# Attention of a one-layer language model: q's projections in front of each half's slots, maximum scores from slot 12 among v's pieces, and the causal masks of the exponentials' scores added on TensorE

## The chip, the cores and the metric

The kernel runs on 1 core of a Trainium2 chip. The metric is the device time of one execution in microseconds (us), the median of several runs. Engines are called as the profile calls them: PE (TensorE matmul), PEld (TensorE weight load), DVE (VectorE), ACT (ScalarE), POOL (GpSimd), SP (SyncE, which here only issues transfers).

## The reference

Embedding with a low-rank addition, then one attention block and one feed-forward block with rounding to 8 bits. Only the attention matters here, at 2 sequences of 1024 tokens, 512 channels, 16 heads of 32:

```python
qkv = jnp.einsum('btc,fc->btf', x, W_qkv)
q, k, v = jnp.split(qkv, 3, axis=-1)
att = jnp.einsum('bhqd,bhkd->bhqk', q, k) / jnp.sqrt(jnp.float32(D))
causal = jnp.tril(jnp.ones((T, T), dtype=bool))
att = jnp.where(causal[None, None], att, -jnp.inf)
att = jax.nn.softmax(att, axis=-1)
out = jnp.einsum('bhqk,bhkd->bhqd', att, v)
```

## The kernel before

Three blocks follow each other: `prepare` (embedding, layer norm, weights of the feed-forward part), `attend` and `feed`. The change is in `attend` alone.

`attend` works in eight halves: 4 groups of 4 heads, times 2 sequences. While half i is attended, half i + 1 is prepared; the first half is prepared alone (a prologue) and the last is attended alone. Every engine runs the same loop, `turns`: first the pieces in `FIRST`, then 48 slots (12 steps of 4 slots), and in each slot first the attention work of the step, then the pieces of the next half that the table `AT` puts there. Each engine is in order, so the table sets the order of the program on all of them.

The pieces of a half being prepared are, in order: the projections k0, k1, q0, q1, v0, v1 (one for each 512 tokens, 12 matmuls each, L884), the transposes vt0 and vt1 of v (L897), 48 score pieces "s" (one matmul of a query tile with up to 512 keys, L906, of which DVE takes the row maxima, masked at L1062 or unmasked at L1067), and two pieces "m" that transpose the finished maxima (L910). In every other half four "w" pieces transpose the weights of the next group (L891). Each piece takes the next of three PSUM banks `work`; PE waits until the piece three before is read. The tables put k0 and k1 in front, q0 and q1 in slots 0 and 1, v0, v1, vt0, vt1 in slots 6, 9, 12 and 14, and the 48 score pieces evenly in slots 19 to 45; the two m pieces stand in slot 47.

q and k are kept as a rounded part (ACT, L979) and a rest (DVE, L1047). Both are copied by transfers into `q_stack` and `k_stack`, which the score matmuls read: once both k pieces are there, SP issues 4 transfers and POOL 8 (`stack`, L760); once both q pieces are there, SP issues 12. PE's first score piece waits for all three (`stack_in`).

A step of the attention takes 128 keys against up to 512 queries. For two pairs of heads (slots 0 and 1) PE makes transposed scores (L961) in one of two PSUM buffers `scoresT`, ACT takes the exponential (L1012) into `probs`; in slot 2 POOL adds the probabilities to a running sum (L860) and PE multiplies those of the step before by v (`values`, L923). The first 4 steps are for the queries 0 to 511, the other 8 for 512 to 1023. Steps 0 to 3 and 8 to 11 (`DIAGONAL`) hold the causal edge: there DVE adds a mask to 128 columns of the scores between PE and ACT (L1101). The four reciprocals of the denominators (L1095) of a half's last queries run on DVE at slot 0 of the next half, ahead of that slot's mask; those of its first queries in slots 25, 27, 29 and 31. The denominators themselves are four matmuls on PE (L935), for the last queries of a half right after the next half's `FIRST`, for the first queries in slot 23.

Of the kernel before, what the change touches and what calls it, by code (L numbers as in the profile page):

```python
# [29 lines left out]
ALU = mybir.AluOpType  # L30
# [4 lines left out]
BF16 = mybir.dt.bfloat16  # L35
# [3 lines left out]
P = 128  # L39
# [4 lines left out]
H, HD = 16, 32  # L44
# [11 lines left out]
NC = S // C  # L56
# [8 lines left out]
def build(nc, x, tok_w, lora_a, lora_b, w_qkv, w_out, w_gate, w_up, w_down, up_idx, down_idx, out):  # L65
# [7 lines left out]
    with ExitStack() as top:  # L73
# [29 lines left out]
        with ExitStack() as ctx:  # L103
            attend(nc, ctx, identf, identb, onesf, xT, w_rows, w_qkv_groups, attnT_dram, feed_loads)
# [4 lines left out]
def allocators(nc, ctx, block):  # L109

    def sb(name, shape, dt=F32):
        return ctx.enter_context(nc.sbuf_tensor(f"{block}_{name}", shape, dt))

    def ps(name, shape, dt=F32):
        return ctx.enter_context(nc.psum_tensor(f"{block}_{name}", shape, dt))

    def sem(name):
        return ctx.enter_context(nc.semaphore(f"{block}_{name}"))

    return sb, ps, sem  # L120


def later(n, k):

    return not isinstance(n, int) or n >= k
# [437 lines left out]
def attend(nc, ctx, identf, identb, onesf, xT, w_rows, w_qkv, attnT_dram, feed_loads):  # L563
# [6 lines left out]
    sb, ps, sem = allocators(nc, ctx, "attn")  # L570
# [4 lines left out]
    q_stack = [sb(f"q_stack{u}", [P, GH, S], F32R) for u in range(2)]  # L575
# [9 lines left out]
    attnT = sb("attnT", [P, 2, C])  # L585
    go = sb("go", [P, 1])
    mask_keys = sb("mask_keys", [P, C], BF16)
    mask_queries = sb("mask_queries", [P, P])

    scoresT = [ps(f"scoresT{u}", [P, 2, C]) for u in range(2)]  # L590
    outT = ps("outT", [P, C])
# [13 lines left out]
    neg_max_made = sem("neg_max_made")  # L605
    max_rows_in = [sem(f"max_rows_in{u}") for u in range(2)]
    scoresT_made = sem("scoresT_made")
    scoresT_masked = sem("scoresT_masked")
    probs_made = sem("probs_made")
    values_made = sem("values_made")  # L610
    probs_added = sem("probs_added")
# [5 lines left out]

    STACKED = [("q", (0, 1, 2)), ("k", (0,)), ("k", (1, 2))]
    RQ = 4
    Q_SLOTS = [0, 1]  # L620
    V_SLOTS = [6, 9, 12, 14]
    FIRST_SCORES = 19

    STEPS = [(c, j, max(c * C, j * P), (c + 1) * C - max(c * C, j * P))
             for c in range(NC) for j in range((c + 1) * C // P)]
    NS = len(STEPS)
    DIAGONAL = [j * P >= c * C for c, j, _, _ in STEPS]
    ND = sum(DIAGONAL)


    SCORES = [(h, t, k0, min(C, (t + 1) * P - k0)) for h in range(GH) for t in range(QT)
# [1 line left out]
    MAKE_V = [(y, c) for y in ("k", "q", "v", "vt") for c in range(NC)]  # L633
# [7 lines left out]


    SLOTS = 4
    FIRST = MAKE_V[:NC]

    def slots(weights):

        at = [[] for _ in range(NS * SLOTS)]
        for slot, piece in zip(Q_SLOTS + V_SLOTS, MAKE_V[NC:]):
            at[slot].append(piece)  # L650
        if weights:
            for n, piece in enumerate(WEIGHTS):
                at[V_SLOTS[-1] + 1 + n].append(piece)
        for n in range(NSC):
            at[FIRST_SCORES + n * (NS * SLOTS - 2 - FIRST_SCORES) // NSC].append(("s", n))
        at[-1] += MAKE_MAX[NSC:]
        return at
# [25 lines left out]
    block = ctx.enter_context(nc.Block())  # L683

    def stacked(i, b, k):

        return (i - b) * (8 * GH * len(STACKED[k][1])) + 16 * GH * len(STACKED[k][1])
# [13 lines left out]
    def count(i, piece):  # L701
        NUMBER[i, piece] = len(NUMBER)
# [3 lines left out]
    for before, now, ahead, weights in halves():  # L706
        if ahead is not None:
            for piece in FIRST:
                count(ahead[0], piece)
# [15 lines left out]
    def turns(eng, prepare, attend_slot, finish, finish_slot):  # L725
# [3 lines left out]
        for before, now, ahead, weights in halves():  # L729
            if ahead is not None:  # L730
                for piece in FIRST:
                    prepare(*ahead, piece, NUMBER[ahead[0], piece])
# [136 lines left out]
    def _(pe):  # L869
# [72 lines left out]
        def attend_slot(i, b, g, s, slot):  # L942
            if s == NS:
                values(i, b, NS - 1)
                return
            if (s, slot) == ONES_AT:
                denominators(i, 0)
            c, j, q0, nq = STEPS[s]
            if slot >= 2:
                if s >= 1 and slot == 2:  # L950
                    values(i, b, s - 1)
                return
            hp = slot
            if s == 0 and hp == 0:
                pe.wait_ge(max_rows_in[b], (i - b) * 16 + 32)
            if later(i, 1) or s >= 1:

                pe.wait_ge(probs_made, i * 2 * NS + max(2 * s + hp - 1, 0))
            for h2 in range(2):
                h = hp * 2 + h2  # L960
                mm = pe.matmul(scoresT[hp][:, h2, 0:nq], k_stack[b][0:3 * HD + 2, h, j * P:(j + 1) * P],  # L961
                               q_stack[b][0:3 * HD + 2, h, q0:q0 + nq], start=True, stop=True)
            mm.then_inc(scoresT_made, 1)

        turns(pe, prepare, attend_slot, finish, 0)

    @block.scalar
    def _(act):
        def prepare(i, b, g, piece, n):
            kind, c = piece  # L970
            u = n % NB
            if kind in "qk":
                y = "qk".index(kind)
                act.wait_ge(work_made, n + 1)
                if c == 0 and later(i, 1):

                    for k in ((0,), (1, 2))[y]:
                        act.wait_ge(stack_in[1 - b][k], stacked(i - 1, 1 - b, k))
                act.activation(qk[:, y, 0, c * C:(c + 1) * C], work[u][:, :], ACT.Copy).then_inc(qk_hi, 1)  # L979
            elif kind == "w":  # L980
                act.wait_ge(work_made, n + 1)
                act.activation(w[:, :, 0, c, :], work[u][:, 0:3 * P].rearrange("p (y c) -> p y c", c=P),
                               ACT.Copy).then_inc(w_hi, 1)
            elif kind == "v":
                act.wait_ge(work_made, n + 1)
                if c == 0:
                    for k in (1, 2):
                        act.wait_ge(stack_in[b][k], stacked(i, b, k))
                act.activation(vT[:, c * C:(c + 1) * C], work[u][:, :], ACT.Copy
                               ).then_inc(work_free[u], 1)  # L990
            elif kind == "vt":
                act.wait_ge(work_made, n + 1)
                act.activation(v[b][:, 4 * c:4 * c + 4, :],
                               work[u][:, :].rearrange("p (t d) -> p t d", d=P), ACT.Copy
                               ).then_inc(work_free[u], 1)

        def attend_slot(i, b, g, s, slot):
            if s < NS and slot < 2:
                c, j, q0, nq = STEPS[s]
                hp = slot  # L1000
                if DIAGONAL[s]:
                    act.wait_ge(scoresT_masked, i * 2 * ND + 2 * sum(DIAGONAL[:s]) + hp + 1)
                else:
                    act.wait_ge(scoresT_made, i * 2 * NS + 2 * s + hp + 1)
                user, ago = slot_user(s)
                if ago == 0 or later(i, 1):
                    if STEPS[user][1] == 0:
                        act.wait_ge(work_made, NUMBER[i - ago, ("d", STEPS[user][0])] + 1)
                    else:
                        act.wait_ge(values_made, (i - ago) * NS + user + 1)  # L1010
                        act.wait_ge(probs_added, (i - ago) * NA + ADDS[user])
                act.activation(probs[:, PROBS_SLOT[s], hp * 2:hp * 2 + 2, 0:nq], scoresT[hp][:, :, 0:nq],  # L1012
                               ACT.Exp, scale=SM_SCALE).then_inc(probs_made, 1)
            if (s, slot) == OUT_AT:
                copy_out(i, 0)
            if (s, slot) == DENOM_AT:
                copy_denom(i, 0)
            if s == NS:
                copy_out(i, NC - 1)

        def copy_out(i, c):
            act.wait_ge(values_made, i * NS + LAST_STEP[c] + 1)
            if later(i, 1) or c > 0:
                act.wait_ge(attn_made, i * NC + c)
            act.activation(out_copy[:, :], outT[:, :], ACT.Copy).then_inc(out_copied, 1)  # L1025

        def copy_denom(i, c):
            n = NUMBER[i, ("d", c)]
            act.wait_ge(work_made, n + 1)
            if later(i, 1) or c > 0:  # L1030
                act.wait_ge(attn_made, i * NC + c)
            act.activation(rdenom[:, :], work[n % NB][:, :], ACT.Copy).then_inc(work_free[n % NB], 1)  # L1032

        def finish(i, b, g):
            copy_denom(i, NC - 1)

        turns(act, prepare, attend_slot, finish, 0)

    @block.vector
    def _(dve):  # L1040
# [54 lines left out]
            dve.reciprocal(rdenom[:, cols], rdenom[:, cols]).then_inc(rdenom_made, 1)  # L1095

        def attend_slot(i, b, g, s, slot):
            if s < NS and slot < 2 and DIAGONAL[s]:
                dve.wait_ge(scoresT_made, i * 2 * NS + 2 * s + slot + 1)
                block = scoresT[slot][:, :, 0:P]  # L1100
                dve.tensor_tensor(block, block, mask_queries[:, :].unsqueeze(1).to_broadcast([P, 2, P]), ALU.add  # L1101
                                  ).then_inc(scoresT_masked, 1)
            if slot in (1, 3):
                k = (s - DENOM_AT[0] - 1) * 2 + slot // 2
                if 0 <= k < RQ:
                    reciprocals(i, 0, k)
# [417 lines left out]
```

## Time and profile before

| what | us |
|---|---|
| median of 3 runs | 996.21 |
| lowest and highest run | 988.01, 1002.54 |
| the profiled execution | 988.3 |
| its span | 986.5 |
| PE busy | 751.1 |
| DVE busy | 682.1 |
| POOL busy | 541.4 |
| ACT busy | 415.9 |

The span runs from the first to the last instruction; 1.8 us of the execution lie around it. The mean granted clock of TensorE is 0.919 of full speed. Busy shares are over the whole program; `attend` runs from about 160 to 735 us.

### The profile page before, as it was taken

Reading aid. Unit: us, or ns where it says so; the run is one execution under the profiler, and the core shown is the slowest. Engines: PE = TensorE matmul, PEld = TensorE weight load, DVE = VectorE, ACT = ScalarE, POOL = GpSimd, SP = SyncE. Lnnn points to the kernel's source line nnn. Section 1 sums busy time; section 2 is a strip of 40 time slices with the busy share of each in tenths; the row PEclk is TensorE's granted clock in tenths of the full one; section 3 lists DMA queues with packets and bytes.
Section 4 is the critical chain, followed back from the end, with each engine's and each line's share of the span. In section 5 each row is a group of like instructions: output and inputs, shape, how many; then the busy total and the mean of one; then the engine's idle time right before and its main releaser. Section 6 shows DMA issues by size and latency. Waiting matters only on the chain. (4 is left out here: it accounts for less than half of the span.)

```text
span 986.5 us, 11463 instructions
## 1 busy us (share of the span) xinstructions
PE 751.1 (76%) x3670; PEld 429.8 (44%) x3685; DVE 682.1 (69%) x1412; ACT 415.9 (42%) x613; POOL 541.4 (55%) x383
## 2 busy tenths in 40 slices
PE   2554555788889898898888898986727889888864
PEld 0222224556455465464554554643214445544431
DVE  3999994372965836738649467495213999999993
ACT  2333332105425235235153352543414677777753
POOL 3968854104746727647549385584741256555542
PEclk9999999859989789799899998997759899999996
DMA  6334452506023042050150320660004111120000
GB/s 194 86 99 142 141 171 76 128 2 160 0 58 94 11 119 54 12 131 9 30 154 12 78 63 13 168 263 8 12 27 144 43 57 52 54 65 22 23 21 33
DMA packets 43822, 74.70 MB, mean 76 GB/s; under 512 B 9453, under 2 KB 20871, under 8 KB 43639
## 3 DMA queue, kind: packets, MB, share of 16 engines
q1 hardware_dynamic: 38375, 59.85, 20.5%
q0 software_dynamic: 5392, 14.16, 5.7%
q8 instruction: 29, 0.48, 0.2%
q14 instruction: 26, 0.21, 0.1%
HBM read 31.63 MB, written 16.92 MB: 49 GB/s over the span
## 5 line engine op out<-in xcount | busy, mean ns | idle before, releaser
L860 POOL TENSOR_TENSOR attn_probs<-attn_probs 128x2048 f32<-128x2048 f32 (+3 forms) x80 | 259.6, 3244 | 128.4 <-ACT attn_probs L1012 73.6
L1012 ACT ACTIVATE attn_probs<-attn_scoresT 128x1024 f32<-128x1024 f32 (+1 forms) x192 | 149.6, 811 | 194.6 <-DVE attn_scoresT L1101 139.7
L906 PE MATMUL attn_work<-attn_k_stack,attn_q_stack 96*128 96x512 f32 (+3 forms) x384 | 143.9, 441 | 29.2 <-DVE attn_part_max L1062 13.0
L884 PE MATMUL attn_work<-xT,attn_w 128*128 128x512 f32 x576 | 150.8, 417 | 1.3 <-DVE attn_w L1052 1.3
L1062 DVE CUSTOM_DVE_ANT_0 attn_work<-attn_work,attn_mask_keys 128x128 f32<-128x128 f32 (+3 forms) x256 | 122.0, 499 | 26.5 <-PE attn_work L906 26.1
L884 PEld LDWEIGHTS attn_work<-xT,attn_w 128*128 128x128 f32 x576 | 115.1, 203 | 34.9 <-issue 9.8
L906 PEld LDWEIGHTS attn_work<-attn_k_stack,attn_q_stack 96*128 96x128 f32 x384 | 77.3, 207 | 119.6 <-DVE attn_part_max L1062 47.8
L961 PE MATMUL attn_scoresT<-attn_q_stack,attn_k_stack 98*128 98x512 f32 (+3 forms) x384 | 107.6, 374 | 20.7 <-ACT attn_probs L1012 19.8
L1453 PE MATMUL feed_gu<-xT,feed_xT 128*128 128x352 bf16 x512 | 84.1, 319 | 24.9 <-DVE feed_gu_sb L1357 24.9
L1101 DVE TENSOR_TENSOR attn_scoresT<-attn_scoresT,attn_mask_queries 128x256 f32<-128x256 f32 x128 | 54.2, 434 | 65.3 <-PE attn_scoresT L961 65.2
L923 PE MATMUL attn_outT<-attn_probs,attn_v 128*32 128x512 f32 (+3 forms) x768 | 91.3, 552 | 5.8 <-ACT attn_out_copy L1025 3.3
L1067 DVE TENSOR_REDUCE attn_part_max<-attn_work 128x1 f32<-128x512 f32 x128 | 86.8, 678 | 12.4 <-PE attn_work L906 12.0
L961 PEld LDWEIGHTS attn_scoresT<-attn_q_stack,attn_k_stack 98*128 98x128 f32 x384 | 67.4, 199 | 53.1 <-ACT attn_probs L1012 34.1
L1047 DVE TENSOR_TENSOR attn_qk<-attn_work,attn_qk 128x512 fp32r<-128x512 f32 x32 | 22.1, 691 | 84.4 <-ACT attn_qk L979 84.4
L1095 DVE RECIPROCAL attn_rdenom<-attn_rdenom 128x128 f32<-128x128 f32 x64 | 57.0, 925 | 25.5 <-ACT attn_rdenom L1032 25.5
L1453 PEld LDWEIGHTS feed_gu<-xT,feed_xT 128*128 128x128 bf16 x512 | 48.8, 99 | 58.3 <-DVE feed_gu_sb L1357 32.8
L531 PE MATMUL prep_lora<-prep_lb,prep_lrowT 16*128 16x512 f32 x32 | 33.1, 1136 | 47.2 <-ACT prep_lrowT L486 47.2
L838 POOL TENSOR_TENSOR attn_go<-onesf 128x1 f32<-128x1 f32 x8 | 1.5, 192 | 113.9 <-DVE attn_qk L1047 113.9
L1442 PE MATMUL feed_proj<-feed_woT,feed_attn_in 128*128 128x512 f32 x128 | 58.7, 601 | 1.6 <-DVE feed_h L1372 0.9
L1357 DVE SCALAR_TENSOR_TENSOR feed_gu_sb<-feed_gu,feed_x_scale,xT 128x1408 f32<-128x1408 f32 x32 | 53.7, 1677 | 4.8 <-PE feed_gu L1453 4.8
L979 ACT ACTIVATE attn_qk<-attn_work 128x512 fp32r<-128x512 f32 x32 | 19.1, 596 | 85.1 <-PE attn_work L884 85.1
L341 POOL TENSOR_TENSOR prep_rounded<-prep_scaled,prep_magic 128x512 bf16<-128x512 f32 (+1 forms) x26 | 40.6, 1561 | 11.8 <-DVE prep_scaled L403 11.2
(115 smaller groups left out, 1156.6 us busy)
## 6 DMA issues: line engine op xcount, KB each, us to landing
attn_q_stack<-attn_qk SPq DMA_DIRECT2D x96, 128.0 KB, 2.5
attn_k_stack<-attn_qk POOLq DMA_DIRECT2D x64, 128.0 KB, 4.7
h_scratch<-prep_hid SPq DMA_DIRECT2D x16, 256.0 KB, 2.1
attn_k_stack<-attn_qk SPq DMA_DIRECT2D x32, 128.0 KB, 3.9
attnT_scratch<-attn_attnT SPq DMA_DIRECT2D x16, 256.0 KB, 2.6
feed_attn_in<-attnT_scratch SPq DMA_DIRECT2D x16, 256.0 KB, 2.8
feed_h_in<-h_scratch SPq DMA_DIRECT2D x16, 256.0 KB, 3.1
out_dram<-feed_y SPq DMA_DIRECT2D x16, 256.0 KB, 2.0
```

The costliest lines, as they stand in the source:

```text
L860: pool.tensor_tensor(sums_at(s), sums_at(s), probs[:, PROBS_SLOT[s], :, 0:nq], ALU.add).then_inc(probs_added, 1)
L884: mm = pe.matmul(bank[:, :], w[:, y, wp, kc, :], xT[:, xp, kc, b * S + c * C:b * S + (c + 1) * C], start=(m == 0 and kc == 0), stop=(m == ...
L906: mm = pe.matmul(bank[:, 0:nk], q_stack[b][0:3 * HD, h, t * P:(t + 1) * P], k_stack[b][0:3 * HD, h, k0:k0 + nk], start=True, stop=True)
L923: mm = pe.matmul(outT[h * HD:(h + 1) * HD, q0 - c * C:q0 - c * C + nq], v[b][:, j, h * HD:(h + 1) * HD], probs[:, PROBS_SLOT[s], h, 0:nq], ...
L961: mm = pe.matmul(scoresT[hp][:, h2, 0:nq], k_stack[b][0:3 * HD + 2, h, j * P:(j + 1) * P], q_stack[b][0:3 * HD + 2, h, q0:q0 + nq], start= ...
L1012: act.activation(probs[:, PROBS_SLOT[s], hp * 2:hp * 2 + 2, 0:nq], scoresT[hp][:, :, 0:nq], ACT.Exp, scale=SM_SCALE).then_inc(probs_made, 1)
L1062: dve.tensor_tensor_reduce(out=work[u][:, 0:nk], in0=work[u][:, 0:nk], in1=mask_keys[:, C - nk:C], scale=-1.0, scalar=3.0e38, op0=ALU.add, ...
L1067: dve.tensor_reduce(part_max[:, k0 // C, h, t:t + 1], work[u][:, 0:nk], AX_X, ALU.max, negate=True).then_inc(work_free[u], 1)
L1095: dve.reciprocal(rdenom[:, cols], rdenom[:, cols]).then_inc(rdenom_made, 1)
L1101: dve.tensor_tensor(block, block, mask_queries[:, :].unsqueeze(1).to_broadcast([P, 2, P]), ALU.add).then_inc(scoresT_masked, 1)
L1442: mm = pe.matmul(proj[:, :], attn_in[:, u, k, :], woT[:, k, :], start=(k == 0), stop=(k == KC - 1))
L1453: mm = pe.matmul(gu[:, k, 0:GC], xT[:, m % 2, kc, :], wguT[:, kc, begin:begin + GC], start=(kc == 0), stop=(kc == KC - 1))
```

## The change

Two numbers lists and one slice move pieces, and the masks of the diagonal steps change engine:

```diff
-    mask_queries = sb("mask_queries", [P, P])
+    mask_queries = sb("mask_queries", [P, P], BF16)
...
-    Q_SLOTS = [0, 1]
-    V_SLOTS = [6, 9, 12, 14]
-    FIRST_SCORES = 19
+    V_SLOTS = [16, 23, 30, 34]
+    FIRST_SCORES = 12
...
-    FIRST = MAKE_V[:NC]
+    FIRST = MAKE_V[:2 * NC]
...
-        for slot, piece in zip(Q_SLOTS + V_SLOTS, MAKE_V[NC:]):
+        for slot, piece in zip(V_SLOTS, MAKE_V[2 * NC:]):
...
                 mm = pe.matmul(scoresT[hp][:, h2, 0:nq], k_stack[b][0:3 * HD + 2, h, j * P:(j + 1) * P],
-                               q_stack[b][0:3 * HD + 2, h, q0:q0 + nq], start=True, stop=True)
+                               q_stack[b][0:3 * HD + 2, h, q0:q0 + nq], start=True, stop=not DIAGONAL[s])
+                if DIAGONAL[s]:
+                    mm = pe.matmul(scoresT[hp][:, h2, 0:P], identb[:, :], mask_queries[:, :],
+                                   start=False, stop=True)
...
-                if DIAGONAL[s]:
-                    act.wait_ge(scoresT_masked, i * 2 * ND + 2 * sum(DIAGONAL[:s]) + hp + 1)
-                else:
-                    act.wait_ge(scoresT_made, i * 2 * NS + 2 * s + hp + 1)
+                act.wait_ge(scoresT_made, i * 2 * NS + 2 * s + hp + 1)
...
-            if s < NS and slot < 2 and DIAGONAL[s]:
-                dve.wait_ge(scoresT_made, i * 2 * NS + 2 * s + slot + 1)
-                block = scoresT[slot][:, :, 0:P]
-                dve.tensor_tensor(block, block, mask_queries[:, :].unsqueeze(1).to_broadcast([P, 2, P]), ALU.add
-                                  ).then_inc(scoresT_masked, 1)
```

The w pieces, which follow the last of `V_SLOTS`, go from slots 15 to 18 to slots 35 to 38, and the loads of the feed-forward weights, which SP issues at piece vt0 of the last half, from slot 12 to slot 30.

PE, from the maxima's second transpose (attn_work1) of the first half on, before. L884 is a projection, in attn_work the three banks in turn; L961 are the exponentials' scores, L923 the product with v:

```order
L910 MATMUL attn_work1<-identf,attn_neg_max_parts 32x128
L884 MATMUL attn_work2<-xT,attn_w 128x512 x12
L884 MATMUL attn_work0<-xT,attn_w 128x512 x12
L961 MATMUL attn_scoresT0<-attn_q_stack0,attn_k_stack0 128x512 x2
L884 MATMUL attn_work1<-xT,attn_w 128x512 x12
L961 MATMUL attn_scoresT1<-attn_q_stack0,attn_k_stack0 128x512 x2
L884 MATMUL attn_work2<-xT,attn_w 128x512 x12
L961 MATMUL attn_scoresT0<-attn_q_stack0,attn_k_stack0 128x384 x2
L961 MATMUL attn_scoresT1<-attn_q_stack0,attn_k_stack0 128x384 x2
L923 MATMUL attn_outT<-attn_probs,attn_v0 32x512 x4
L884 MATMUL attn_work0<-xT,attn_w 128x512 x12
L961 MATMUL attn_scoresT0<-attn_q_stack0,attn_k_stack0 128x256 x2
```

The same place on PE after the change (L881 is the projection, L958 the scores, L961 now the mask's matmul):

```order
L907 MATMUL attn_work1<-identf,attn_neg_max_parts 32x128
L881 MATMUL attn_work2<-xT,attn_w 128x512 x12
L881 MATMUL attn_work0<-xT,attn_w 128x512 x12
L881 MATMUL attn_work1<-xT,attn_w 128x512 x12
L881 MATMUL attn_work2<-xT,attn_w 128x512 x12
L958 MATMUL attn_scoresT0<-attn_q_stack0,attn_k_stack0 128x512
L961 MATMUL attn_scoresT0<-attn_mask_queries,identb 128x128
L958 MATMUL attn_scoresT0<-attn_q_stack0,attn_k_stack0 128x512
L961 MATMUL attn_scoresT0<-attn_mask_queries,identb 128x128
L958 MATMUL attn_scoresT1<-attn_q_stack0,attn_k_stack0 128x512
L961 MATMUL attn_scoresT1<-attn_mask_queries,identb 128x128
```

Four projections now stand in a row, and each score matmul of a diagonal step has a mask's matmul behind it; steps 0 to 2 have no projection between them.

PE around the start of the score pieces of the same half, before (the last v transpose, then a w piece, step 4, and the first score pieces of the next half, L906 with k_stack1):

```order
L897 MATMUL attn_work0<-identf,attn_qk 128x128 x4
L891 MATMUL attn_work1<-identf,w_rows 128x128 x3
L961 MATMUL attn_scoresT0<-attn_q_stack0,attn_k_stack0 128x512 x2
L891 MATMUL attn_work2<-identf,w_rows 128x128 x3
L961 MATMUL attn_scoresT1<-attn_q_stack0,attn_k_stack0 128x512 x2
L891 MATMUL attn_work0<-identf,w_rows 128x128 x3
L923 MATMUL attn_outT<-attn_probs,attn_v0 32x128 x4
L891 MATMUL attn_work1<-identf,w_rows 128x128 x3
L906 MATMUL attn_work2<-attn_k_stack1,attn_q_stack1 128x128
L906 MATMUL attn_work0<-attn_k_stack1,attn_q_stack1 128x256
```

And after, from slot 12 (step 3) to v0 in slot 16 (the score pieces are L903):

```order
L958 MATMUL attn_scoresT0<-attn_q_stack0,attn_k_stack0 128x128
L961 MATMUL attn_scoresT0<-attn_mask_queries,identb 128x128
L903 MATMUL attn_work0<-attn_k_stack1,attn_q_stack1 128x128
L903 MATMUL attn_work1<-attn_k_stack1,attn_q_stack1 128x256
L958 MATMUL attn_scoresT1<-attn_q_stack0,attn_k_stack0 128x128
...
L903 MATMUL attn_work1<-attn_k_stack1,attn_q_stack1 128x512
L903 MATMUL attn_work2<-attn_k_stack1,attn_q_stack1 128x128
L958 MATMUL attn_scoresT0<-attn_q_stack0,attn_k_stack0 128x512 x2
L881 MATMUL attn_work0<-xT,attn_w 128x512 x12
```

The first score piece, which waits for the stacks, stood behind all projections and v's transposes and now stands ahead of v0, v1, vt0, vt1 and the w pieces.

PE in the prologue, where nothing is attended yet, before:

```order
L891 MATMUL attn_work<-identf,w_rows 128x128 x12
L884 MATMUL attn_work<-xT,attn_w 128x512 x72
L897 MATMUL attn_work<-identf,attn_qk 128x128 x8
L906 MATMUL attn_work<-attn_k_stack,attn_q_stack 128x128
L906 MATMUL attn_work<-attn_k_stack,attn_q_stack 128x256
```

and after:

```order
L888 MATMUL attn_work<-identf,w_rows 128x128 x12
L881 MATMUL attn_work<-xT,attn_w 128x512 x48
L903 MATMUL attn_work<-attn_k_stack,attn_q_stack 128x128
L903 MATMUL attn_work<-attn_k_stack,attn_q_stack 128x256
L903 MATMUL attn_work<-attn_k_stack,attn_q_stack 128x384
L903 MATMUL attn_work<-attn_k_stack,attn_q_stack 128x512 x2
L903 MATMUL attn_work<-attn_k_stack,attn_q_stack 128x128
L881 MATMUL attn_work<-xT,attn_w 128x512 x12
```

Of the 72 projection matmuls 48 stay ahead of the first score piece; the 24 of v stand among the score pieces.

## Rows read from the trace of the kernel before

**Rows 1.** The page, part 1: busy time, share of the span, instructions.

```profile
PE 751.1 (76%) x3670; PEld 429.8 (44%) x3685; DVE 682.1 (69%) x1412; ACT 415.9 (42%) x613; POOL 541.4 (55%) x383
```

**Rows 2.** The timeline of POOL: where k transfers are let go, the second and the eighth time.

```profile
224.66 0.19 POOL L838 TENSOR_TENSOR attn_go<-onesf 128x1 f32<-128x1 f32 x1 [47.58 <-DVE attn_qk L1047]
...
619.58 0.19 POOL L838 TENSOR_TENSOR attn_go<-onesf 128x1 f32<-128x1 f32 x1 [11.16 <-DVE attn_qk L1047]
```

**Rows 3.** Windows: busy time (instructions) of each engine, granted clock, DMA share.

```profile
575.21:605.99 30.78, 27.40 (x144) 14.05 (x140) 28.74 (x89) 13.10 (x17) 24.59 (x8) 1.00 0.03 9
610.16:618.00 7.84, 7.84 (x30) 6.05 (x27) 0.69 (x1) 1.19 (x2) 0.00 (x0) 0.70 0.03 6
...
189.25:215.00 25.75, 23.66 (x48) 13.41 (x48) 24.36 (x80) 0.00 (x0) 0.00 (x0) 0.50 0.00 0
```

**Rows 4.** The timeline of PE, one half: start, us, line, idle before and releaser.

```profile
554.03 1.06 PE L935 MATMUL attn_work<-attn_probs,onesf 128*32 128x512 f32 x8
...
555.60 2.91 PE L884 MATMUL attn_work<-xT,attn_w 128*128 128x512 f32 x12
...
571.77 0.44 PE L961 MATMUL attn_scoresT<-attn_q_stack,attn_k_stack 98*128 98x128 f32 x2
572.04 0.62 PE L897 MATMUL attn_work<-identf,attn_qk 128*128 128x128 f32 x4
...
572.77 0.64 PE L923 MATMUL attn_outT<-attn_probs,attn_v 128*32 128x256 f32 x8
...
573.75 1.17 PE L961 MATMUL attn_scoresT<-attn_q_stack,attn_k_stack 98*128 98x512 f32 x4
574.85 0.42 PE L923 MATMUL attn_outT<-attn_probs,attn_v 128*32 128x128 f32 x8
575.21 0.49 PE L906 MATMUL attn_work<-attn_k_stack,attn_q_stack 96*128 96x128 f32 x2
...
605.35 0.64 PE L923 MATMUL attn_outT<-attn_probs,attn_v 128*32 128x256 f32 x8
609.06 0.58 PE L910 MATMUL attn_work<-identf,attn_neg_max_parts 128*32 128x128 f32 x2 [3.07 <-DVE attn_neg_max_parts L1080]
609.57 0.66 PE L923 MATMUL attn_outT<-attn_probs,attn_v 128*32 128x128 f32 x8
610.16 7.90 PE L884 MATMUL attn_work<-xT,attn_w 128*128 128x512 f32 x24
```

**Rows 5.** The timeline of SP, and of its q transfers the time to landing.

```profile
564.49 7.73 SPq L760 DMA_DIRECT2D attn_q_stack<-attn_qk  x12
...
attn_q_stack<-attn_qk SPq DMA_DIRECT2D x12, 128.0 KB, 2.4
```

**Rows 6.** The timeline of PE, the prologue and the last half.

```profile
165.30 16.60 PE L884 MATMUL attn_work<-xT,attn_w 128*128 128x512 f32 x72 [1.26 <-DVE attn_w L1052]
...
189.25 2.40 PE L906 MATMUL attn_work<-attn_k_stack,attn_q_stack 96*128 96x128 f32 x6 [4.41 <-issue]
...
676.80 1.21 PE L961 MATMUL attn_scoresT<-attn_q_stack,attn_k_stack 98*128 98x512 f32 x4 [0.95 <-DMA attn_q_stack<-attn_max_rows]
...
687.13 0.83 PE L961 MATMUL attn_scoresT<-attn_q_stack,attn_k_stack 98*128 98x128 f32 x4
```

**Rows 7.** The timeline of DVE: a q rest in the prologue, reciprocals of the last half.

```profile
177.13 0.69 DVE L1047 TENSOR_TENSOR attn_qk<-attn_work,attn_qk 128x512 fp32r<-128x512 f32 x1 [2.03 <-ACT attn_qk L979]
...
676.54 3.39 DVE L1095 RECIPROCAL attn_rdenom<-attn_rdenom 128x128 f32<-128x128 f32 x4 [2.57 <-ACT attn_rdenom L1032]
```

**Rows 8.** The timeline of PE: bf16 matmuls of 128x128, in the feed and the prepare block.

```profile
898.38 0.78 PE L1470 MATMUL feed_turned<-identb,feed_t_rounded 128*128 128x128 bf16 x11
...
148.28 0.63 PE L519 MATMUL prep_wturned<-identb,prep_rounded 128*128 128x128 bf16 x4
```

**Rows 9.** Groups of one half (548 to 614): busy, mean ns, idle before.

```profile
L906 PE MATMUL attn_work<-attn_k_stack,attn_q_stack 96*128 96x512 f32 (+3 forms) x48 | 16.6, 401 | 3.0 <-DVE attn_part_max L1062 1.8 <-DVE attn_part_max L1067 1.0
...
L1101 DVE TENSOR_TENSOR attn_scoresT<-attn_scoresT,attn_mask_queries 128x256 f32<-128x256 f32 x16 | 6.8, 435 | 6.6 <-PE attn_scoresT L961 6.6
```

More of the change, by code:

```diff
@@ L607, in attend @@
     scoresT_made = sem("scoresT_made")
-    scoresT_masked = sem("scoresT_masked")
     probs_made = sem("probs_made")
@@ L627, in attend @@
     DIAGONAL = [j * P >= c * C for c, j, _, _ in STEPS]
-    ND = sum(DIAGONAL)
     SCORES = [(h, t, k0, min(C, (t + 1) * P - k0)) for h in range(GH) for t in range(QT)
```

## The prediction

> **What bounds the kernel now.** I read the page's busy times first: PE is the busiest engine, with 751 us of 986, and DVE comes next with 682 [rows 1]. Such shares mix three blocks, so the second view was one half of the attention. POOL lets its k transfers go once a half: between the second time, 224.66, and the last, 619.58, lie six halves, 65.8 us each [rows 2].
>
> The third view is the timeline of PE, which splits one half's period into five stretches [rows 4]:
> - the maxima's transposes and one product, 609.06 to 610.16: 1.1 us
> - k0 and k1 in front, 24 matmuls: 7.9 us
> - the head, from the denominators at 554.03 to the first score piece at 575.21: 21.2 us, with q, v, their transposes and steps 0 to 4
> - the scoring, 575.21 to 605.99: 30.8 us
> - PE's wait for DVE's last maxima: 3.1 us
>
> The sum is 64.1; the halves that also transpose weights (w) run longer. In the head PE is full. In the scoring the window shows DVE at 28.74 of 30.78 us and PE at 27.40 [rows 3]: DVE sets that pace, and PE's idle time ahead of L906 is put down to DVE [rows 9]. So the bound alternates: PE, then DVE. The change moves PE work into the stretch that DVE bounds, and takes masks off DVE. The question is whether PE still fits there.
>
> **Part 1: q in front, nothing among steps 0 to 2.** The front grows by 24 matmuls. Twelve take 2.91 us in a dense stream [rows 4], so it is 7.9 + 5.8 = 13.7 us.
>
> The head then ends at slot 12, where the first score piece waits for the stacks, and everything that PE has yet to do is queued behind it. When can it go? In the prologue the fourth projection ends at 165.30 + 48 x 0.231 = 176.4 [rows 6], and DVE's q rest is done at 177.82 [rows 7]: 1.4 us. Then SP issues 12 transfers, which takes it 7.73 us, and the last lands 2.4 us after its issue [rows 5]: with 0.1 for the start, 10.2 us. In the prologue it was 189.25 - 177.82 = 11.4 [rows 6]. So the score piece starts 11.6 to 12.8 us after the last projection; I take 12.1. Before, this chain lay under v's projections and cost nothing.
>
> PE on its own would be there earlier. In the last half, which has no pieces, step 0 starts at 676.80 and step 3 at 687.13, 10.3 us [rows 6]; some 2.3 of it is a mask that stood behind 3.39 us of reciprocals on DVE [rows 7] and now doesn't. With 1.06 for the denominators that is 9 us. PE waits about 3 us for transfers, a new stall, once a half.
>
> Front and head come to 13.7 + 12.1 = 25.8 us against 29.1: a gain of 3.3.
>
> **Part 2: the scoring takes in the rest.** It keeps PE's 27.4 us and takes in, by rows 4: v0 and v1, 5.8; vt0 and vt1, 1.3; the scores of step 3 (two records of about 0.44), 0.9, and of step 4, 1.2; two products, 0.64 + 0.42. That is 10.2. The w pieces were in the stretch before and remain in the half; they cancel.
>
> **Part 3: the masks.** Step 3 and steps 8 to 11 put 20 mask matmuls into the scoring. No row shows one. Eleven bf16 matmuls of this size take 0.78 us in a dense stream, 0.07 each; four of them take 0.63, 0.16 each [rows 8]. I take 0.1, nearer to the dense stream, and get 2.0 us (1.4 to 3.2). The other 12 lie in the head under the wait for transfers and cost nothing. The Trainium skill (TensorE: Matmul & The Clock Gate, "Wait — 56ns, not 53.3ns?") has 55.6 ns from start to start for 128 columns. An estimate from that page is 1.1 us for the 20, where the rows give 2.0; it would take 6 us off the total.
>
> DVE loses 16 masks of 0.435 us in a half [rows 9], 6.8 us, of which 7 or 8 were in the scoring. Without them its work there is about 26 us. It was the bound; now it isn't, so this alone buys nothing more.
>
> PE's work in the scoring is 27.4 + 10.2 + 2.0 = 39.6 us. From below: L906's records hold 16.6 us for 48 matmuls, which in a dense stream of 0.243 would be 11.7 [rows 9]; if all 4.9 were waiting, it is 34.7, and with the cheapest masks 34.1. From above: masks at 0.16 add 1.2, and the steps where DVE also has two reciprocals add up to 2.6: 43.4. I take 39.0, since some of those records is waiting. The three banks give DVE and PE little to run apart, so I don't go lower. Against 30.8 the scoring loses 8.2.
>
> **The sum.** The period becomes 1.1 + 13.7 + 12.1 + 39.0 + 3.1 = 69.0 against 64.1: 4.9 us longer, seven times, 34 us.
>
> The prologue: its first score piece waits for the transfers as before, until 189.25, but v's 24 matmuls and the transposes now come after it. The stretch of the score pieces ran 25.75 us with DVE at 24.36 and PE at 23.66, at a granted clock of 0.50 (1.2 GHz) [rows 3]. PE has no room there at that clock. Two bursts of 2.9 us, less what DVE has left in two banks (some 1.05), cost 3.7; all of v's work at half the clock costs over 10. I take +5.
>
> The last half has only the masks changed. Its first exponential goes about 2.3 us sooner (above); -2.5, between -5 and 0, since POOL's sums set the later steps.
>
> Together 34 + 5 - 2.5 = +36.5. The profiled execution took 988.3 (span 986.5), the median is 996.2: the runs scatter by 14 us, and the profiled one is near the lowest. On the profile's own basis the result is 1024.8, on the median's 1032.7. I forecast the median: 1033 us.
>
> **The rivals.**
> 1. *The clock falls too.* The new stall and the thin steps 0 to 2 let TensorE fall to 1.2 GHz, and the first score pieces and v0 run slow. For it: after the 3.1 us wait the 24 matmuls in front take 7.9 us, not 5.8, with a mean clock of 0.70 [rows 3, 4]. Against it: the head keeps PE some two thirds busy. Price: once more 2.1 us a half, 15 us: 1048. The same page of the Trainium skill ("What's actually happening") says that the throttled clock is the default and activity releases it; the window at 0.70 agrees, and it speaks against this change.
> 2. *PE packs better.* Where L906's records are mostly waiting, the scoring takes 36.3 (between 34.1 and 39): 66.3 a period, +2.2, 15 us; with the prologue at 3.7 and the last half, +17: 1013, within 2%.
> 3. *The other side: the stretches even out.* DVE's load is now spread and 7 masks lighter; were PE to slip its added work into its idle 3.4 us and the stretched records, the scoring would stay at about 31.5, the pace of DVE. The period would be 61.5, -2.6, 18 us; with +1 and -2.5, 976, 2% faster. It decides at 34.1 us of scoring, the lower bound above, below which the period is shorter than now. The dense stream speaks against it.
> 4. *The early start does not bite*: the head takes PE longer than the transfers, and there is no stall. Then the head is PE's own 12 us and the time is the forecast's.
>
> **How the numbers follow.** Forecast (with rival 4) 0.50, the clock 0.21, better packing 0.20, evening out 0.05, some other new wait (SP's loads of the feed weights now stand at slot 30, closer to the maxima's transfers) 0.04. A measurement of this kernel tells about 2% from no change, here 20 us. Slower by over 2% are the forecast but for its low end, the clock and the last: 0.73. Within 2%: 0.22. Faster: 0.05. The range goes from 998, which leaves out the evening out and a part of the packing, to 1062, the scoring at 43.4 or the clock with a dearer prologue. Of the likeliest case alone it is 1020 to 1050.
>
> **What would show it.** In the profile after: four projections in 13 to 14 us; then an idle of about 3 us ahead of the first L903 of each half, with transfers of q_stack as releaser, 12 us after the last projection; 36 to 42 us from there to the wait for the maxima, with PE over 90% busy and DVE below 80%; mask matmuls at 0.07 to 0.16 of PE's time each; a period near 70. No idle there and a period below 64 would prove me wrong, and so would a scoring stretch at which DVE is still above 90%.

## The result, and the profile after

The changed kernel is slower: 1042.7 us as the median of 4 runs against 997.8 for the kernel before, ratio 1.046 (95% interval 1.038 to 1.055). The forecast was 1033, in a range of 998 to 1062. The profiled execution has a span of 1040.4 us, where before's had 986.5.

The page of the profile after, parts 1 and 5, answers to [rows 1] and [rows 9]; the columns are as there:

```profile
PE 784.9 (75%) x3941; PEld 454.5 (44%) x3941; DVE 644.9 (62%) x1284; ACT 422.5 (41%) x613; POOL 540.9 (52%) x383
...
L903 PE MATMUL attn_work<-attn_k_stack,attn_q_stack 96*128 96x512 f32 (+3 forms) x384 | 146.6, 439 | 67.8 <-DMA attn_q_stack<-attn_qk 35.9
L1059 DVE CUSTOM_DVE_ANT_0 attn_work<-attn_work,attn_mask_keys 128x128 f32<-128x128 f32 (+3 forms) x256 | 123.0, 500 | 107.4 <-PE attn_work L903 105.9
```

DVE is 37 us less busy, since the masks are gone, and idles 107 us ahead of its masked maxima, nearly all of it until PE delivers; in the kernel before that was 26.5 us. PE idles 68 us ahead of the score pieces, over half of it put down to the q transfers.

The timeline of PE over a half without w pieces answers to [rows 4]:

```profile
587.06 0.58 PE L907 MATMUL attn_work<-identf,attn_neg_max_parts 128*32 128x128 f32 x2 [1.61 <-DVE attn_neg_max_parts L1077]
...
588.16 12.15 PE L881 MATMUL attn_work<-xT,attn_w 128*128 128x512 f32 x48
600.24 1.07 PE L932 MATMUL attn_work<-attn_probs,onesf 128*32 128x512 f32 x8
...
612.96 0.77 PE L903 MATMUL attn_work<-attn_k_stack,attn_q_stack 96*128 96x128 f32 x2 [4.52 <-issue]
...
617.77 4.42 PE L881 MATMUL attn_work<-xT,attn_w 128*128 128x512 f32 x12
...
629.15 3.01 PE L881 MATMUL attn_work<-xT,attn_w 128*128 128x512 f32 x12
...
657.54 0.39 PE L907 MATMUL attn_work<-identf,attn_neg_max_parts 128*32 128x128 f32 x2 [3.54 <-DVE attn_neg_max_parts L1077]
```

The rows show the front (48 matmuls), the head to 612.96 with a wait of 4.52 us at its end, scoring to 654.0, wait for the maxima. v0, the first large piece after the wait, takes 4.42 us for 12 matmuls where v1 takes 3.01. The SP queue and the windows of the same half (busy time and instructions of PE, PEld, DVE, ACT, POOL; granted clock; DMA) give the reasons; they answer to [rows 5] and [rows 3]:

```profile
601.77 8.19 SPq L757 DMA_DIRECT2D attn_q_stack<-attn_qk  x12
```

```profile
613.00:617.00 4.00, 4.00 (x19) 2.67 (x20) 1.85 (x7) 0.38 (x1) 1.36 (x2) 0.50 0.00 0
617.00:622.00 5.00, 5.00 (x15) 3.95 (x15) 1.08 (x5) 1.02 (x1) 0.00 (x0) 0.60 0.00 0
...
612.96:653.99 41.03, 39.60 (x212) 23.31 (x212) 27.65 (x83) 16.86 (x23) 24.71 (x9) 0.90 0.02 7
```

SP is done issuing at 609.96, and the last transfer lands some 3 us later, at 612.87, 0.1 us ahead of the score piece: the wait is for the transfers, though the row says "issue". After it the clock is 0.50, TensorE's lower level of 1.2 GHz, for over 4 us. Over the scoring PE is busy 39.60 of 41.03 us and DVE 27.65, where it was 27.40 and 28.74 of 30.78.

In a half with w pieces the wait is longer. The timelines of PE and SP there, and its DMA issues (count, KB each, us to landing):

```profile
396.63 0.77 PE L903 MATMUL attn_work<-attn_k_stack,attn_q_stack 96*128 96x128 f32 x2 [6.72 <-DMA attn_q_stack<-attn_qk]
```

```profile
381.19 0.59 SPq L766 DMA_DIRECT2D w_rows<-in_L_attn_W_qkv_dram  x1
383.23 8.60 SPq L757 DMA_DIRECT2D attn_q_stack<-attn_qk  x12
```

```profile
attn_q_stack<-attn_qk SPq DMA_DIRECT2D x12, 128.0 KB, 5.7
w_rows<-in_L_attn_W_qkv_dram SPq DMA_DIRECT2D x1, 768.0 KB, 11.0
```

The load of the next weights stands in SP's queue just ahead of the q transfers, which then land 5.7 us after issue, not 2.4. It stood ahead of them before too, but 5.4 us ahead (360.10 and 365.52) and not 2.0, and they landed 2.9 us after issue.

By the starts of the maxima's transposes (L910, after L907), the prologue ends at 225.3, not 215.9: 9.5 us. The seven halves with a preparation take 501.7, not 457.1: 44.6 us, 6.4 each. What follows takes 313.4 and 313.5, so the last half is as it was. Together 54 us, the difference of the spans. The medians differ by 45: the profiled execution of the kernel before was near its fastest, so spans and periods show the loss some 9 us larger than the runs do. Its four periods without w scatter from 62.9 to 65.6 us, with mean granted clocks of 0.97 to 0.89, so a difference of less than 1 us between two single traces says little.

### The profile page after: what moved, and what is told of

The parts are those of the page before. It is cut to its first block and busy times, and to the rows that moved or that the text cites. A ratio compares the mean times of both kernels' runs of the same rounds, so it can differ in the third digit from the quotient of the medians.

```text
span 1040.4 us, 11862 instructions
## 1 busy us (share of the span) xinstructions
PE 784.9 (75%) x3941; PEld 454.5 (44%) x3941; DVE 644.9 (62%) x1284; ACT 422.5 (41%) x613; POOL 540.9 (52%) x383
## 5 line engine op out<-in xcount | busy, mean ns | idle before, releaser
L903 PE MATMUL attn_work<-attn_k_stack,attn_q_stack 96*128 96x512 f32 (+3 forms) x384 | 146.6, 439 | 67.8 <-DMA attn_q_stack<-attn_qk 35.9
L881 PE MATMUL attn_work<-xT,attn_w 128*128 128x512 f32 x576 | 155.7, 432 | 1.5 <-DVE attn_w L1049 1.3
L881 PEld LDWEIGHTS attn_work<-xT,attn_w 128*128 128x128 f32 x576 | 121.7, 214 | 37.4 <-issue 9.3
L958 PE MATMUL attn_scoresT<-attn_q_stack,attn_k_stack 98*128 98x512 f32 (+3 forms) x384 | 130.3, 416 | 9.4 <-ACT attn_probs L1009 6.8
L903 PEld LDWEIGHTS attn_work<-attn_k_stack,attn_q_stack 96*128 96x128 f32 x384 | 75.6, 211 | 129.4 <-issue 82.0
L1064 DVE TENSOR_REDUCE attn_part_max<-attn_work 128x1 f32<-128x512 f32 x128 | 87.7, 685 | 64.5 <-PE attn_work L903 63.7
L958 PEld LDWEIGHTS attn_scoresT<-attn_q_stack,attn_k_stack 98*128 98x128 f32 x384 | 80.2, 216 | 43.8 <-ACT attn_probs L1009 29.8
L961 PE MATMUL attn_scoresT<-attn_mask_queries,identb 128*128 128x128 bf16 x256 | 61.6, 244 | 0.0
L1474 PE MATMUL feed_down<-xT,feed_tT 128*128 128x512 bf16 x176 | 44.9, 408 | 5.4 <-ACT feed_tT L1291 5.4
```

What stands on the lines that cost most here:

```text
L881: mm = pe.matmul(bank[:, :], w[:, y, wp, kc, :], xT[:, xp, kc, b * S + c * C:b * S + (c + 1) * C], start=(m == 0 and kc == 0), stop=(m == ...
L903: mm = pe.matmul(bank[:, 0:nk], q_stack[b][0:3 * HD, h, t * P:(t + 1) * P], k_stack[b][0:3 * HD, h, k0:k0 + nk], start=True, stop=True)
L961: mm = pe.matmul(scoresT[hp][:, h2, 0:P], identb[:, :], mask_queries[:, :], start=False, stop=True)
L1064: dve.tensor_reduce(part_max[:, k0 // C, h, t:t + 1], work[u][:, 0:nk], AX_X, ALU.max, negate=True).then_inc(work_free[u], 1)
```

## The experiments

Ten kernels ran, each against the kernel before on the same chip. In this table, "with w" is the mean period of the three halves that also transpose weights, "without w" that of the other four, both in the profiled execution; "prologue" is the start of the first L910 or its like.

| run | ratio (95% interval) | prologue | with w | without w |
|---|---|---|---|---|
| before | 1 | 215.9 | 67.2 | 63.8 |
| after | 1.046 (1.038, 1.055) | 225.3 | 73.9 | 70.0 |
| e1_masks_pe | 0.989 (0.984, 0.995) | 217.5 | 67.7 | 62.5 |
| e2_order_only | 1.063 (1.057, 1.070) | 223.3 | 78.3 | 70.0 |
| e3_v0_slot10 | 1.033 (1.026, 1.040) | 222.2 | 73.6 | 65.9 |
| e4_filler | 1.040 (1.034, 1.046) | 224.5 | 75.0 | 67.4 |
| e5_w_load_last | 1.039 (1.036, 1.042) | 224.9 | 71.5 | 69.7 |
| e6_q_front_only | 0.983 (0.978, 0.987) | 218.0 | 66.1 | 62.5 |
| e7_v_early | 1.000 (0.997, 1.004) | 217.1 | 67.8 | 63.7 |
| e8_double_masks | 1.049 (1.044, 1.054) | 226.2 | 75.1 | 69.9 |
| e9_v_late_19 | 1.011 (1.003, 1.018) | 223.0 | 70.7 | 64.2 |
| e10_q_front_17 | 0.998 (0.995, 1.000) | 217.3 | 69.0 | 63.0 |

**Masks alone (e1) and order alone (e2).** e1 is the kernel before with the mask parts of the change; e2 is the changed order with the masks left on DVE.

> The kernel before with only the masks moved to TensorE; pieces in their old slots. Theory A (the order is what costs, a mask matmul costs 0.1 us or less of PE's time): the scoring stretch is bound by DVE, which loses 7 masks of about 0.37 us there, so it shortens by 2 to 2.6 us in each of seven halves and the last half by some 2 us; ratio to before 0.98 to 0.99. Rival B (the mask matmuls are what costs: 256 records of 0.24 us, 61.6 us of PE's time, on the path): slower than before, ratio 1.03 to 1.06.

> The changed kernel's order of pieces with the masks left on DVE. Theory A: nearly all of the loss is there, as PE's added work in the scoring and the wait for the transfers don't come from the masks: ratio to before 1.035 to 1.05. Rival B (the masks' matmuls cost): ratio 1.00 to 1.02.

The masks on TensorE make the kernel 1.1% faster; the order alone makes it 6.3% slower. The rival with dear mask matmuls is out.

The gain of e1 is not where theory A put it. Its scoring takes 30.9 to 31.0 us in three of the four halves without w, against 30.8 [rows 3]; what shrinks is PE's wait for the maxima, from 3.07 us [rows 4] to 1.60 in all seven halves, 10 us together. The timeline of PE in e1:

```profile
604.92 0.27 PE L909 MATMUL attn_work<-identf,attn_neg_max_parts 128*32 128x128 f32 x1 [1.60 <-DVE attn_neg_max_parts L1079]
```

About half of it is that DVE starts the last operations 0.6 us after PE is done, not 1.3. The other half is the first of them, 0.43 us instead of 1.18; the last section says why.

e2 lies above what I expected: with the order changed, the masks on TensorE win back 1.7%, more than in the old order, and all of it in the halves with w (78.3 to 73.9). There the scoring of e2 has PE busy 43.03 of 47.50 us at a clock of 0.86, against 40.89 of 43.60 at 0.93 in the changed kernel:

```profile
399.80:447.30 47.50, 43.03 (x206) 24.72 (x206) 33.09 (x96) 18.71 (x27) 29.47 (x10) 0.86 0.03 12
```

```profile
396.60:440.20 43.60, 40.89 (x224) 23.87 (x224) 29.79 (x87) 19.09 (x27) 26.85 (x9) 0.93 0.02 7
```

(The first window is e2's, the second the changed kernel's; columns as above.) More waiting and a lower clock go together here; which came first these runs don't tell.

In the halves without w, e2's period is the changed kernel's, 70.0 us, but PE waits elsewhere: 4.39 us ahead of step 1 for the exponentials of step 0, whose masks stand behind the reciprocals on DVE, and 0 to 0.4 us for the transfers. The head is as long, 12.6 to 13.4 us, as in rival 4 of the prediction. The scoring then runs at the upper clock in three of the four, in 37.8 to 38.0 us.

**The price of a mask matmul (e8).** Each is issued twice:

```diff
                 if DIAGONAL[s]:
+                    pe.matmul(scoresT[hp][:, h2, 0:P], identb[:, :], mask_queries[:, :],
+                              start=False, stop=False)
                     mm = pe.matmul(scoresT[hp][:, h2, 0:P], identb[:, :], mask_queries[:, :],
```

> The changed kernel with each mask matmul issued twice (the masked scores are twice as far below, their exponential is 0 all the same): 256 matmuls more, 20 of 32 in each scoring. Theory A (0.07 to 0.16 us each where PE is full, nothing where it waits): 10 to 22 us more than the changed kernel, ratio to before 1.056 to 1.068. Rival B (each costs its record of 0.24 us): 50 to 60 us more, ratio 1.10.

Twice the matmuls cost 0.3%, about 3 us of the medians and 5.4 of the spans, and the intervals overlap: less than either theory said. The timelines of PE in the changed kernel and in e8 show why:

```profile
601.24 0.49 PE L958 MATMUL attn_scoresT<-attn_q_stack,attn_k_stack 98*128 98x512 f32 x1
601.58 0.23 PE L961 MATMUL attn_scoresT<-attn_mask_queries,identb 128*128 128x128 bf16 x1
601.61 0.48 PE L958 MATMUL attn_scoresT<-attn_q_stack,attn_k_stack 98*128 98x512 f32 x1
```

```profile
605.59 0.48 PE L958 MATMUL attn_scoresT<-attn_q_stack,attn_k_stack 98*128 98x512 f32 x1
605.90 0.23 PE L961 MATMUL attn_scoresT<-attn_mask_queries,identb 128*128 128x128 bf16 x1
605.97 0.22 PE L963 MATMUL attn_scoresT<-attn_mask_queries,identb 128*128 128x128 bf16 x1
606.00 0.48 PE L958 MATMUL attn_scoresT<-attn_q_stack,attn_k_stack 98*128 98x512 f32 x1
```

A record is 0.23 us long, but from one score matmul to the next it is 0.37 us with one mask and 0.41 with two: the second costs 0.04. Without a mask it is 0.24 [rows 4], so the first costs about 0.12. Over all such pairs at the upper clock the medians are 0.24, 0.36 and 0.42, so a second costs 0.06.

**The wait for the transfers (e3, e4, e5).** e3 puts v0 in slot 10 (`V_SLOTS = [10, 23, 30, 34]`). e4 adds work whose result is overwritten:

```diff
                 if c == 0:
...
+                    for kc in range(12):
+                        pe.matmul(bank[:, :], w[:, 0, 0, kc % KC, :], xT[:, 0, kc % KC, b * S:b * S + C],
+                                  start=True, stop=True)
                     for k in range(3):
                         pe.wait_ge(stack_in[b][k], stacked(i, b, k))
```

e5 moves the call of `load_w` in SP's `prepare` from piece q0 to behind the q transfers of q1.

> The changed kernel with v0 in slot 10, ahead of the first score piece, instead of slot 16. Theory A: v0's 12 matmuls (2.9 us, 4.4 at the low clock) run in the 4.5 us in which PE waits for the q transfers, and leave the scoring, so each half loses 3 to 4.5 us and the prologue some 3: 24 to 34 us less than the changed kernel, ratio to before 1.01 to 1.02. Rival C (the time is set by the sum of PE's work or by DVE, and the wait only moves): within 8 us of the changed kernel, ratio 1.04 to 1.05.

> The changed kernel with 12 projection matmuls more, whose result is overwritten, ahead of each half's wait for the stacks: more work for PE, all of it in the wait. Theory A with a fall of the clock: the wait stays (its end is set by the transfers) but the clock is at its upper level after it: v0 in slot 16 takes 2.9 us and not 4.4, each half gains 1.5 to 2.5 us, the prologue 2 to 6; ratio to before 1.03 to 1.037. Without a fall of the clock that matters: unchanged, 1.046. Rival D (PE would not really be idle there): the 12 matmuls add 2.9 us a half, ratio 1.065.

> The changed kernel with the load of the next group's weights (768 KB) issued by SP behind the 12 q transfers instead of ahead of them. Theory A (in the three halves that have this load it shares the DMA engines with the q transfers, and with q in front that now ends PE's wait, 6.7 to 8.9 us there against 4.5 in the others): the wait falls to about 4.5 us in those three halves, 7 to 12 us less in all, ratio to before 1.033 to 1.039. Rival (the longer wait has another reason, as the w pieces or the masks): unchanged, 1.046.

e3 gains 1.3% on the changed kernel, less than expected: in halves without w 4.1 us each, in those with w 0.3, where a wait of 4.2 to 5.9 us remained. e4 is the telling one: with 12 matmuls more in each half it is no slower than the changed kernel. The ratio is 0.6% lower, but the intervals overlap, so the argument rests on the traces: the periods without w are 2.6 us shorter, and v0 runs at full pace there. Its timeline of PE, with the added matmuls at L902:

```profile
605.20 3.01 PE L902 MATMUL attn_work<-xT,attn_w 128*128 128x512 f32 x12
609.65 0.50 PE L906 MATMUL attn_work<-attn_k_stack,attn_q_stack 96*128 96x128 f32 x2 [1.44 <-DMA attn_q_stack<-attn_qk]
...
612.55 3.03 PE L881 MATMUL attn_work<-xT,attn_w 128*128 128x512 f32 x12
```

The window of its scoring:

```profile
609.65:647.38 37.73, 36.24 (x212) 20.73 (x212) 27.59 (x83) 16.87 (x23) 25.06 (x9) 1.00 0.02 7
```

The head did not grow, so PE was idle there; v0 takes 3.03 us, not 4.42, and the scoring 37.73, not 41.03. The clock is a price of its own: 2.6 us in each of the four halves without w. In those with w it won nothing (75.0 against 73.9): the filler left a wait of 4.5 to 6.2 us there.

e5 behaves as expected: in the halves with w the wait goes from 6.7 to 4.50 us (of its timeline of PE, the row that answers to 396.63 above), and their period falls by 2.4 us, 7 in all; the others' falls by 0.3.

```profile
392.64 0.77 PE L903 MATMUL attn_work<-attn_k_stack,attn_q_stack 96*128 96x128 f32 x2 [4.50 <-issue]
```

**The order taken apart (e6, e9, e7, e10).** All have the masks on TensorE and q in front, and differ in two lines, here e6's against the changed kernel:

```diff
-    V_SLOTS = [16, 23, 30, 34]
-    FIRST_SCORES = 12
+    V_SLOTS = [6, 9, 12, 14]
+    FIRST_SCORES = 19
```

e9 keeps the changed kernel's V_SLOTS with scores from slot 19; e7 has V_SLOTS 2, 5, 8, 10 and scores from 15; e10 is e6 with scores from 17.

> The kernel before with the masks on TensorE and q's projections in front; v, w and the score pieces in their old slots (6, 9, 12, 14 and from 19). Theory A (what costs is that v stands behind the first score piece): front and head together stay at 29 us, as v's work lies under the transfers; ratio to before 0.985 to 0.997, like the masks alone (0.989). Rival (q in front itself costs, as the exponentials start 6 us later and POOL's sums with them): ratio 1.01 to 1.03.

> The changed kernel with the score pieces from slot 19 again, v's pieces left late (16, 23, 30, 34). Theory A has two parts, and this run parts them. No wait for the transfers is expected (slot 19 comes some 15 us after the last projection, the stacks 12), so what is left over the run with q in front alone (0.9825) is the price of v's work among the score pieces: PE then has some 34 us in a stretch that DVE ends in 31, and it comes in bursts; 3 to 4 us a half: ratio 1.003 to 1.012. Rival (the early score pieces and the wait cost little, v's place is all): above 1.035.

> Masks on TensorE, q in front, v's pieces early in slots 2, 5, 8, 10, the w pieces from 11, score pieces from slot 15. Theory A: no idle of more than 1 us ahead of the first score piece, since v's 5.8 us and 1.3 of transposes lie under the transfers; the score pieces have four slots more, so DVE's stretch is less tight; ratio to before 0.97 to 0.99. Rival (PE is already full and the earlier start gives nothing): 0.989 as with the masks alone, or above.

> Masks on TensorE, q in front, v in its old slots (6, 9, 12, 14), score pieces from slot 17 instead of 19. DVE ends the scoring of the run with q in front alone; two slots more for it, after the stacks are there (12 us after the last projection, slot 17 comes at 15 or more), could give 0 to 1.5 us a half: ratio 0.970 to 0.983. Rival (with less haste on DVE its last maxima meet POOL's sums, as in the run with v early, where the wait for the maxima was 3.4 us and not 1.6): 0.985 to 0.995.

e6 is the fastest of all, 1.7% under the kernel before: q in front costs nothing while v's projections still lie over the transfers. With v late (e9) the ratio rises by 0.028, within what I expected, and with the scores from slot 12 besides, the changed kernel, by another 0.036. The even 3 to 4 us a half that I gave for e9 didn't come, so its agreement is partly luck: the halves without w lose 1.7 us, those with w 4.6, and the prologue 5.0. In the halves with w the first score piece does wait for transfers, 1.4 to 2.8 us, and the scoring runs at a granted clock of 0.84 to 0.92. The windows of the scoring in e6 and in e9:

```profile
573.00:603.00 30.00, 25.83 (x148) 12.69 (x146) 26.80 (x81) 11.24 (x15) 26.57 (x8) 1.00 0.03 9
```

```profile
593.57:628.10 34.53, 31.83 (x180) 17.24 (x176) 27.36 (x83) 15.40 (x21) 25.70 (x9) 1.00 0.02 9
```

In e6 DVE and POOL are fullest; in e9 PE is, though it still idles 2.7 us in the stretch. That its work comes in bursts which three banks don't smooth is my reading; no run varied the banks.

e7 and e10 missed: more slots for the score pieces gave nothing or lost. In e10 the halves with w are the slow ones (69.0 against 66.1 in e6); in e7 the wait for the maxima is 3.4 us, not 1.6, the rival that e10's text names. Why e10's halves with w lose 3 us stays open; their scoring takes 35.4 to 36.1 us at a granted clock of 0.90 to 0.91, against 33.0 at 0.95 in e6.

## Why the prediction was right, and where its sizes were off

- **The sign and the mechanism** held. The order costs (e2), as PE's work moves into the stretch that DVE had bounded (e9, +2.8%) and the early score piece waits for the transfers with all of PE's queue behind it (e9 to the changed kernel, +3.6%, which includes the steps that move from the head into the scoring). The forecast's +36.5 us stands against 45 by the medians.
- **Front, 13.7 us**: its 48 matmuls took 12.15, as less of it ran at the lower clock. The 7.9 for 24 matmuls I had read from the half after the one of [rows 4], whose own period is 62.9 us (546.13 to 609.06), not the 64.1 of my sum.
- **Head, 12.1 us**: 12.6 to 13.2 in halves without w, with a wait of 4.4 to 5.0, not 3. In the second and third half with w it was 14.9 and 15.6. There the sum left out the weights' load, which now stands close ahead of the q transfers, 2.4 us a half by e5.
- **Scoring, 39.0 us**: 40.0 to 41.0, and 43.2 to 44.7 with w. That PE was busy 39.60, just what I had worked out, is luck: my 39.6 was for the upper clock, and at that clock e4 shows PE busy 36.24 in 37.73 us. So PE packs better than I forecast, as in rival 2 (36.3), and the clock falls too, as in rival 1. I gave the two as alternatives; both happened, against each other. e4 puts the clock's price at 2.6 us a half, where I had 2.1.
- **The w pieces "cancel"**: not by stretch, but in the period they do. Before, the head of the second and third half with w took 22.9 us against 21.2, 1.7 more; now the scoring takes about 3 more, 43.6 against 40.0 to 41.0. But the wait for the maxima is 1.6 us in these halves and 3.5 in the others. Once the weights' load is out of the way (e5), a half with w is 1.8 us longer than one without, where it was 3.4 before.
- **Masks, 0.1 us each**: by their place in the stream 0.12 for the first and 0.04 for a second. "This alone buys nothing more" was wrong for the new order (e2 to the changed kernel, -1.7%); in the old one it buys 1.1% (e1), in the wait for the maxima, which the sum left at 3.1 us. In the changed kernel that wait is 1.6 or 3.5.
- **Prologue, +5 us**: +9.5. I took the case near the full clock, but the window ran at 0.60, and v0's 12 matmuls took 4.60 us in it, after a wait of 12.88. Some of the 9.5 isn't the order's: with the masks alone (e1) the prologue ends 1.6 us later than in the kernel before, with the order alone (e2) 7.4 later.

```profile
191.63 2.40 PE L903 MATMUL attn_work<-attn_k_stack,attn_q_stack 96*128 96x128 f32 x6 [12.88 <-DMA attn_q_stack<-attn_qk]
194.31 4.60 PE L881 MATMUL attn_work<-xT,attn_w 128*128 128x512 f32 x12 [0.27 <-DVE attn_part_max L1059]
...
189.00:200.00 11.00, 7.76 (x22) 5.62 (x22) 3.63 (x13) 0.60 (x1) 0.00 (x0) 0.60 0.10 19
```

- **Last half, -2.5 us**: nothing, though its first exponential came 1.6 us sooner after the maxima (5.72 against 7.32). That POOL's sums take up what the sooner exponentials give is likely from the exponentials' waits for POOL in both traces, but no run tested it.

Most signs to look for were there: the idle ahead of the first L903, PE over 90% busy and DVE below 80% in the scoring, a period of 70 without w. The four projections took 12.1 to 12.7 us in those halves, not 13 to 14, and with w the scoring was beyond 42.

## What to carry to other kernels

Work that stands between a transfer's issue and its first use is cover, and it is lost when the use moves ahead of it, even if every engine's total stays the same; what stands behind the waiting instruction in an in-order queue waits with it. Two stretches with different bounds can be evened out only by moving the work of the engine that is full, into one where it has room: here 12 us of PE's work went where PE had 3. And look at what shares a queue with a transfer before making it critical.

## What the runs showed of the hardware that was not expected

A small DVE instruction can last until its neighbour on POOL ends. The first operation on the finished maxima, on 128x32 values with both inputs in SBUF, takes 0.19 us in the prologue, where POOL is idle, and 1.43 us in the half above. The timelines of DVE and of POOL there:

```profile
654.58 1.43 DVE L1071 TENSOR_TENSOR attn_neg_max<-attn_part_max 128x32 f32<-128x32 f32 x1
656.05 0.18 DVE L1074 CAST attn_neg_max_parts<-attn_neg_max 128x32 fp32r<-128x32 f32 x1
656.26 1.13 DVE L1077 TENSOR_TENSOR attn_neg_max_parts<-attn_neg_max,attn_neg_max_parts 128x32 f32<-128x32 f32 x1
```

```profile
653.62 2.34 POOL L857 TENSOR_TENSOR attn_probs<-attn_probs 128x1024 f32<-128x1024 f32 x1
...
656.04 1.31 POOL L857 TENSOR_TENSOR attn_probs<-attn_probs 128x512 f32<-128x512 f32 x1
```

The first operation ends at 656.01, 0.05 us after POOL's longer sum, and the third at 657.39, 0.04 after the shorter one. So it is in all twelve traces, in each of the seven halves with POOL at work: the first operation takes 0.43 to 1.49 us, by when it starts, and always ends within 0.05 us after one of POOL's sums. The Trainium skill (SBUF — State Buffer, "Who interferes with whom") says that a tensor_tensor with both inputs in SBUF contends with GpSimd's reads, for a pair of ports that is an exclusive lock. The trace agrees, with these ends.

The copy between the two has one input and takes 0.18 us, but that shows little, as it starts just when POOL changes from one sum to the next. In one half of e3 it started 0.01 us after a sum had begun and took 1.29:

```profile
496.67 1.29 DVE L1074 CAST attn_neg_max_parts<-attn_neg_max 128x32 fp32r<-128x32 f32 x1
```

This is part of why the wait for the maxima is 1.6 us in some halves and 3.1 or 3.5 in others; how late DVE is plays in too, and no experiment moved the sums alone.
